# Routed expert tiles of an attention and expert layer: separate slots for row numbers and weights, token slots released by TensorE, and a sum of four rows as contiguous additions

### Which function is being tuned?

```python
def ffn(x, gate_w, gate_b, ..., w1_routed, w2_routed, w3_routed):   # x: 16 x 128 x 256
    scores = jax.nn.sigmoid(jnp.einsum('ed,btd->bte', gate_w, x)) + gate_b
    weights, indices = jax.lax.top_k(scores, 4)
    weights = weights / weights.sum(-1, keepdims=True)
    router_probs = (weights[..., None] * jax.nn.one_hot(indices, 16)).sum(-2)
    h1 = jnp.einsum('btd,edc->btec', x, w1_routed)
    h2 = jnp.einsum('btd,edc->btec', x, w3_routed)
    experts_out = jnp.einsum('btec,ecd->bted', silu(h1 * h2), w2_routed)
    routed_out = jnp.einsum('bted,bte->btd', experts_out, router_probs)
    return shared_out + routed_out
```

### What does the change do?

The tile `xt` keeps 8 slots and only the 256 values of a row. Weight and row number go to a new tile `meta` with 16 slots, loaded by a second DMA for each tile. An `xt` slot is loaded again once TensorE has transposed its tile; a `meta` slot once the results of the tile 16 earlier are stored. The loops over tiles go in steps of 16 instead of 8; there are still 80 tiles. The sum over the four rows of a token is an addition of rows 0, 1 to rows 2, 3 (512 columns into `yh`) and an addition of the two halves (256 columns), where a reduction read 1,024 columns with a stride; a `yg` slot is released after the first of these.

```diff
--- before.py
+++ after.py
@@ -38,8 +38,9 @@
 ROW = N + 2
 W13_DVE = 10
 TS = 8
-TILES = -(-((B * D * TOPK - E) // P + E) // TS) * TS
-LAST = TILES - TS
+LT = 2 * TS
+TILES = -(-((B * D * TOPK - E) // P + E) // LT) * LT
+LAST = TILES - LT
 YROWS = B * D * TOPK
 YSLOTS = 4
 OSLOTS = 4
@@ -164,12 +165,12 @@
             ("xtt", [P, 2, 2, 2 * P], F32R))
         w2_hi, tril, padrow = over(
             values_at, route_at, ("w2_hi", [P, 2, E, N], F32R), ("tril", [P, E, E], F32), ("padrow", [P, ROW], F32))
-        big, tab, h1, hu, hs, hst, ysb, xt = over(
+        big, tab, h1, hu, hs, hst, ysb, xt, meta = over(
             route_at, end_at, ("big", [P, E, E], F32), ("tab", [P, 10, E], F32),
             ("h1", [P, 2, HID], F32), ("hu", [P, 2, HID], F32), ("hs", [P, 2, 2 * P], F32),
             ("hst", [P, 2, 3, P], F32R),
-            ("ysb", [P, TS, N], F32), ("xt", [P, TS, ROW], F32))
-        yg, yo = over(keys_at, values_at, ("yg", [P, YSLOTS, TOPK, N], F32), ("yo", [P, OSLOTS, N], F32))
+            ("ysb", [P, TS, N], F32), ("xt", [P, TS, N], F32), ("meta", [P, LT, ROW - N], F32))
+        yh, yg, yo = over(keys_at, values_at, ("yh", [P, YSLOTS, 2, N], F32), ("yg", [P, YSLOTS, TOPK, N], F32), ("yo", [P, OSLOTS, N], F32))
 
         ident = cst_sb[:, C_ID:C_ID + P]
         iota16 = cst_sb[:, C_IOTA:C_IOTA + E]
@@ -253,6 +254,7 @@
         pad_ready = sem("pad_ready")
         pad_stored = sem("pad_stored")
         xt_loaded = [sem(f"xt_loaded{i}") for i in range(TS)]
+        meta_loaded = [sem(f"meta_loaded{i}") for i in range(LT)]
         xtt_ready = sem("xtt_ready")
         xtth_taken = sem("xtth_taken")
         xtt_taken = sem("xtt_taken")
@@ -383,15 +385,18 @@
             sp.wait_ge(plan_done, 1)
 
             def load_tile(i, k):
+                base = sp.value_load(tabi[1:2, bass.ds(i + k, 1)], min_val=0, max_val=SLOTS - P)
+                if past(i, TS - k):
+                    sp.wait_ge(xtt_ready, i + k - TS + 1)
+                sp.dma_start(xt[:, k % TS, :], xs[bass.ds(base, P), 0:N]).then_inc(xt_loaded[k % TS], 16)
                 if past(i):
-                    sp.wait_ge(y_stored[k], uses(i))
-                base = sp.value_load(tabi[1:2, bass.ds(i + k, 1)], min_val=0, max_val=SLOTS - P)
-                sp.dma_start(xt[:, k, :], xs[bass.ds(base, P), :]).then_inc(xt_loaded[k], 16)
-
-            for k in range(TS):
+                    sp.wait_ge(y_stored[k % TS], uses(i, k - TS))
+                sp.dma_start(meta[:, k, :], xs[bass.ds(base, P), N:ROW]).then_inc(meta_loaded[k], 16)
+
+            for k in range(LT):
                 load_tile(0, k)
-            with sp.Fori(TS, LAST + 1, TS) as i:
-                for k in range(TS):
+            with sp.Fori(LT, LAST + 1, LT) as i:
+                for k in range(LT):
                     load_tile(i, k)
 
             for k in range(TS):
@@ -399,7 +404,7 @@
 
             def load_choices(b, k):
                 if past(b):
-                    sp.wait_ge(yg_step, 2 * (b + k - YSLOTS) + 1)
+                    sp.wait_ge(yg_step, 3 * (b + k - YSLOTS) + 1)
                 sp.dma_start(yg[:, k], ys[bass.ds((b + k) * D * TOPK, D * TOPK), :].rearrange("(p k) n -> p k n", k=TOPK))\
                     .then_inc(yg_loaded[k], 16)
 
@@ -482,7 +487,8 @@
 
             for i in range(TILES):
                 pool.wait_ge(y_taken, i + 1)
-                pool.indirect_dma_start(ys, bass.IndirectOffsetOnAxis(ap=xt[:, i % TS, N + 1:N + 2].bitcast(U32), axis=0),
+                pool.wait_ge(meta_loaded[i % LT], 16 * (i // LT + 1))
+                pool.indirect_dma_start(ys, bass.IndirectOffsetOnAxis(ap=meta[:, i % LT, 1:2].bitcast(U32), axis=0),
                                         ysb[:, i % TS, :], None, bounds_check=YROWS - 1, oob_is_err=False).then_inc(y_stored[i % TS], 16)
 
         @block.scalar
@@ -631,15 +637,15 @@
                     if within(i, k):
                         silu(i, k)
 
-            tiles(0, range(-2, TS))
-            with act.Fori(TS, LAST - TS + 1, TS) as i:
-                tiles(i, range(TS))
-            tiles(LAST, range(TS + 1))
+            tiles(0, range(-2, LT))
+            with act.Fori(LT, LAST - LT + 1, LT) as i:
+                tiles(i, range(LT))
+            tiles(LAST, range(LT + 1))
 
 
             with act.Fori(0, B - OSLOTS + 1, OSLOTS) as b:
                 for k in range(OSLOTS):
-                    act.wait_ge(yg_step, 2 * (b + k) + 2)
+                    act.wait_ge(yg_step, 3 * (b + k) + 3)
                     act.dma_start(out[bass.ds(b + k, 1)].rearrange("o p n -> (o p) n"), yo[:, k]).then_inc(out_stored[k], 16)
             for i in range(OSLOTS):
                 act.wait_ge(out_stored[i], 16 * (B // OSLOTS))
@@ -1206,9 +1212,10 @@
 
             def take_y(i, k):
                 dve.wait_ge(y_ready, i + k + 1)
+                dve.wait_ge(meta_loaded[k % LT], uses(i, k, LT) + 16)
                 if past(i, TS - k):
                     dve.wait_ge(y_stored[k % TS], uses(i, k))
-                dve.tensor_scalar(ysb[:, k % TS, :], m_ps[k % 2][:, 0:N], xt[:, k % TS, N:N + 1], None, ALU.mult).then_inc(y_taken, 1)
+                dve.tensor_scalar(ysb[:, k % TS, :], m_ps[k % 2][:, 0:N], meta[:, k % LT, 0:1], None, ALU.mult).then_inc(y_taken, 1)
 
             def tiles(i, ks):
                 for k in ks:
@@ -1221,18 +1228,20 @@
                     if within(i, k - 2):
                         take_y(i, k - 2)
 
-            tiles(0, range(-2, TS))
-            with dve.Fori(TS, LAST - TS + 1, TS) as i:
-                tiles(i, range(TS))
-            tiles(LAST, range(TS + 2))
+            tiles(0, range(-2, LT))
+            with dve.Fori(LT, LAST - LT + 1, LT) as i:
+                tiles(i, range(LT))
+            tiles(LAST, range(LT + 2))
 
 
             def combine(b, k):
                 dve.wait_ge(yg_loaded[k], uses(b, slots=YSLOTS) + 16)
                 if past(b):
                     dve.wait_ge(out_stored[k], uses(b, slots=OSLOTS))
-                dve.tensor_reduce(yo[:, k, :], yg[:, k].rearrange("p k n -> p n k"), AX.X, ALU.add).then_inc(yg_step, 1)
-                dve.wait_ge(yg_step, 2 * (b + k) + 1)
+                dve.tensor_tensor(yh[:, k], yg[:, k, 0:2, :], yg[:, k, 2:4, :], ALU.add).then_inc(yg_step, 1)
+                dve.wait_ge(yg_step, 3 * (b + k) + 1)
+                dve.tensor_tensor(yo[:, k, :], yh[:, k, 0, :], yh[:, k, 1, :], ALU.add).then_inc(yg_step, 1)
+                dve.wait_ge(yg_step, 3 * (b + k) + 2)
                 dve.tensor_tensor(yo[:, k, :], yo[:, k, :], x_all[:, bass.ds(b + k, 1), :].rearrange("p o n -> p (o n)"), ALU.add)\
                     .then_inc(yg_step, 1)
 
```

### Where does the old version spend its time?

How to read it: one execution, slowest core, us unless ns; L and a number is a source line. 1 busy time by engine, 2 the same in 40 slices (tenths; PEclk the granted TensorE clock), 3 DMA queues, 4 the chain that set the end, 5 groups by cost and what they waited for, 6 DMA issues and landing times.

```text
span 690.9 us, 13835 instructions
## 1 busy us (share of the span) xinstructions
PE 537.2 (78%) x3618; PEld 388.8 (56%) x3618; DVE 492.5 (71%) x1296; ACT 343.1 (50%) x898; POOL 291.4 (42%) x309
## 2 busy tenths in 40 slices
PE   2158899999999999999999953079899989999100
PEld 1024556666666656666656521068888878888100
DVE  5057566788777785877875369967777767777597
ACT  1111466656566564666657675045565555655000
POOL 6543233455564455544233346804343434444200
PEclk9656799999999998999999975569999999999655
DMA  5144344445454454534521062423333333332595
GB/s 137 46 123 138 105 125 124 116 134 133 122 144 122 133 130 123 142 100 126 140 80 36 32 281 87 90 70 105 108 119 101 109 102 111 101 116 72 164 269 174
DMA packets 59118, 82.75 MB, mean 120 GB/s; under 512 B 7891, under 2 KB 50778, under 8 KB 58931
## 3 DMA queue, kind: packets, MB, share of 16 engines
q1 hardware_dynamic: 48691, 61.98, 31.4%
q0 software_dynamic: 6912, 16.86, 8.2%
q10 hardware_dynamic: 3456, 3.16, 1.5%
HBM read 47.67 MB, written 36.26 MB: 121 GB/s over the span
## 4 chain that ended last, share of the span: by engine, by line
DMA 37%; SPq 21%; PE 18%; DVE 12%; issue 7%; ACT 2%; POOL 1%; DVEq 0%; POOLq 0%; ACTq 0%
DMA stage<-hl 22%; SPq L324 8%; SPq L336 7%; DMA ys<-ysb,xt 6%; PE t_ps L868 4%; DVE yo L1234 4%; DMA xt<-xs 4%; DMA mstage<-nmt 4%; PE m_ps L891 3%; DVE tcol L1173 2%; PE s_ps L856 2%; PE o_ps L702 2%; PE t_ps L690 2%; PE m_ps L758 1%; SPq L345 1%
## 5 line engine op out<-in xcount | busy, mean ns | idle before, releaser
L942 DVE TENSOR_REDUCE nm<-s_ps 128x2 f32<-128x512 f32 x256 | 171.1, 682 | 73.3 <-PE s_ps L679 71.6
L517 ACT ACTIVATE pt<-t_ps 128x512 f32<-128x512 f32 x256 | 139.3, 599 | 65.3 <-PE t_ps L690 63.5
L485 POOL DMA_INDIRECT ys<-ysb,xt x80 | 78.2, 977 | 119.8 <-DVE ysb L1211 116.7
L679 PE MATMUL s_ps<-kbd,qs 96*128 96x512 f32 x256 | 107.2, 495 | 22.3 <-DMA kbd<-stage 15.6
L690 PE MATMUL t_ps<-qs,kbd 104*128 104x256 f32 x512 | 90.0, 295 | 9.4 <-ACT pt L517 4.6
L690 PEld LDWEIGHTS t_ps<-qs,kbd 104*128 104x128 f32 x512 | 77.4, 191 | 27.0 <-ACT pt L517 10.9
L702 PE MATMUL o_ps<-pt,vt 128*32 128x256 f32 x1024 | 82.5, 394 | 0.0
L868 PE MATMUL t_ps<-w_hi,xtt 128*128 x320 | 79.4, 330 | 1.8 <-DVE xtt L1190 1.8
L451 POOL DMA_INDIRECT xs<-rows,slotu x64 | 65.2, 1019 | 21.6 <-issue 17.5
L679 PEld LDWEIGHTS s_ps<-kbd,qs 96*128 96x128 f32 x256 | 46.4, 200 | 47.1 <-DVE nm L942 17.8
L891 PE MATMUL m_ps<-w_hi,hst 128*128 x240 | 68.2, 313 | 0.6 <-DVE hst L1204 0.6
(11 more groups left out here) (133 smaller groups left out, 1038.3 us busy)
## 6 DMA issues: line engine op xcount, KB each, us to landing
stage<-hl SPq DMA_DIRECT2D x96, 128.0 KB
xt<-xs SPq DMA_DIRECT2D x80, 129.0 KB, 2.1
yg<-ys SPq DMA_DIRECT2D x16, 512.0 KB, 4.9
qs<-stage SPq DMA_DIRECT2D x16, 384.0 KB
kbd<-stage SPq DMA_DIRECT2D x64, 96.0 KB
w_lo<-w SPq DMA_DIRECT2D x16, 352.0 KB, 8.9
w_lo<-w SPq DMA_DIRECT2D x1, 4096.0 KB, 13.3
x_all<-x SPq DMA_DIRECT2D x16, 128.0 KB, 2.1
```

What stands on the lines that cost most here:

```text
L485: pool.indirect_dma_start(ys, bass.IndirectOffsetOnAxis(ap=xt[:, i % TS, N + 1:N + 2].bitcast(U32), axis=0), ysb[:, i % TS, :], None, boun ...
L517: act.activation(pt[:, pair % 2, 2 * hh:2 * hh + 2, :].rearrange("p j n -> p (j n)"), t_ps[hh][:, :], ACT.Exp, scale=SCALE).then_inc(exp_d ...
L679: mm = pe.matmul(s_ps[hh][:, :], qs[0:QK, b % QSLOTS, g, c * P:(c + 1) * P], kbd[0:QK, b % QSLOTS, g, 2 * hh:2 * hh + 2, :].rearrange("p j ...
L942: dve.tensor_reduce(nm[:, b % 2, at:at + HG * NC + 1:HG * NC], s_ps[hh][:, :].rearrange("p (j n) -> p j n", j=2), AX.X, ALU.max, negate=Tr ...
```

### What were the times without the change?

| | before |
|---|---|
| Time, median of 3 runs (lowest to highest) | 696.19 us (695.56 to 696.66) |
| Profiled execution: its time, its span | 692.69 us, 690.9 us |
| TensorE busy | 537.2 us (78%) |
| VectorE busy | 492.5 us (71%) |
| GpSimd busy | 291.4 us (42%) |
| Expert tiles | about 455 to 642 us |
| Last stores land, first `yg` load begins | about 646.4 us |
| Combine stage | 649.9 us (first reduction) to 688.5 us (last addition) |
| Granted TensorE clock from 470 to 640 us, as share of full | 1.00 |
| DMA from 490 to 530 us: share of its engines' time, data moved | 0.37, 111 GB/s |
| DMA from 650 to 656 us | 0.99, 328 GB/s |
| DMA from 662 to 668 us | 1.03, 274 GB/s |
| Packets of all transfers; those under 512 B | 59,118; 7,891 |

### Did it help?

Run time went down by 3.4%.

| | before | after |
|---|---|---|
| Time, median (lowest to highest) | 696.42 us (695.56 to 697.37) | 673.54 us (668.91 to 673.78) |
| Span of the profiled execution | 690.9 us | 671.3 us |
| First hidden-layer matmul of the tiles | 454.8 us | 458.1 us |
| Tile stage, from there to the first `yg` load | 191.6 us (to 646.4) | 178.9 us (to 637.0) |
| Combine stage, first `yg` load to last addition's end | 42.1 us | 32.0 us |

The changed kernel is faster: ratio 0.9655, 95% interval 0.9612 to 0.9699. The profile places 12.7 us of the gain in the tile stage and 10.1 us in the combine stage. The attention stage, which the change leaves alone, ended 3.3 us later in this profile. Its end lies between 451.6 and 459.3 us in the profiles used here, with no order by what was changed. One kernel's profile fell in a slower state of the chip, and no figure is taken from that profile.

A forecast was written before the change was run, and what follows sets the result against it. The prediction took TensorE to bound the expert tiles and VectorE the combine stage after them. Gains of 13 us in the tiles and 7.5 us in the combine sum to 20.5 us, giving 675.5 us, range 668 to 683.

The forecast's parts named there:

- the ends of the range: Whole kernel: 27 us gained with no load wait left and VectorE's pace, 13 us with two thirds of the waits gone.
- the tile term: Expert tiles: 13 of the 14.7 us that TensorE's transposes waited for token loads taken as gained.
- the release as forecast: Expert tiles: token slots released by TensorE's own transpose, so loads are issued about seven tiles before their use.
- The feared delay by 128 extra pieces of 8 bytes for each tile: Expert tiles: small pieces delay stores and loads, TensorE waits, combine stays bound by transfers; 699 us, chance of slower 0.02.
- VectorE's pace in the combine stage: Combine stage: 0.70 us for the 512-column addition, about 1.75 us for a step, a gain of 0.6 us.
- The transfers as the limit there: Combine stage: 640 KB a step at 328 GB/s gives 2.0 us; 1.9 us taken, so 16 steps gain 7.5 us.
- The drain: After the tiles: the drain of the last stores was to stay as it is.

### Why was the prediction right in its sum, and where its steps failed?

The forecast was 675.5 us with a range of 668 to 683, from 13 us in the expert tiles and 7.5 us in the combine stage. The measured time was 673.54 us against 696.42, ratio 0.9655 (0.9612 to 0.9699): 22.9 us less. Its arithmetic is loose in places: 696.19 less 20.5 is 675.7, and the ends of the range don't come out of the parts named for them. All waits of 14.7 us and VectorE's pace (16 x 0.62 = 9.9 us) make 24.6 us, not 27; two thirds of the waits and a combine step of 2.0 us make 9.8 + 5.9 = 15.7 us, not 13.

**The main cause.** Two stages that follow each other were each shortened by its own part of the change. The tile stage went from 191.6 to 178.9 us, because TensorE no longer waited for token loads that had hung on the store of an earlier tile: such waits fell from 11.0 us to none. The combine stage went from 42.1 to 32.0 us, because VectorE read its operands in order. The tile part alone took 680.99 us (ratio 0.9771), the new sum alone 686.99 us (ratio 0.9865). The two gains add to 3.6%, and both together measured 3.45%.

**The size of the tile term: close, and partly by luck.** The forecast took 13 us of the transposes' 14.7 us of waiting. But 3.7 us of these belong to the first two loads, ahead of the first hidden-layer matmul, which nothing hides, and after the change that wait was 4.2 us. Within the stage 11.0 us could go, all of them went, and the stage gained 12.7 us. Some 0.8 us more come from TensorE's clock, which the forecast did not have: it stood at half (0.50) for the first 5.23 us of the stage before and for 3.58 us after, and at half the six hidden-layer matmuls of a tile took 2.12 us, at full 0.96. The other 0.9 us aren't placed.

**What took the waits away: the release as forecast, and a hand-over that it overlooked.** The forecast named one thing, the release of token slots by TensorE instead of by the store, and expected a load to start about seven tiles before its use. That is what the trace shows: from the ninth tile on a load started 6.3 to 16.8 us before its transposes, median 14.6 us or 6.8 tiles of 2.15 us, where it had been 2.6 us. What the forecast left out is the time between the store's landing and the load. It summed a store of 2.39 us and a load of 2.07 us, but in the rows that it read the store lands at 581.85 us and the load starts at 582.68 us. In those 0.83 us the queue reads the tile's row number into a register and works out the address. The diff moves that read ahead of the wait, and the gap is then 0.16 us. The chain of the kernel before passes through twelve such hand-overs, ten of 0.81 to 0.96 us and two of 3.6 and 3.8 us with a turn of the queue's loop in them, so 12 x 0.65 = 7.8 us was to be had, if TensorE stood waiting at all of them. That one swap in the kernel before gave a ratio of 0.9809 (0.9764 to 0.9855), as much as the whole tile part (0.9771, 0.9700 to 0.9841) within the intervals.

How much is due to each depends on the order in which they are added. With the release by the store put back in the changed kernel the stage was 184.4 us, so on top of the early read the release gave 5.5 us; 4.1 us of this are waits, and about 1 us is TensorE's clock, which stood at half for the first 5.7 us of the stage instead of 3.6. Four kernels with early read and release by the store had stages of 183.2 to 188.7 us, mean 185.7; three with the late read had 191.6 to 193.0, mean 192.4; three with the release by TensorE, all with the early read, had 178.8 to 180.8, mean 179.5. So the early read gave about 6.7 us, and the release on top of it about 6.2 us. The release by TensorE with the late read was not run. As the loads of the changed kernel start at least 6.3 us ahead of their use and need about 2.1 us to land, 0.65 us more would hardly reach TensorE: the release alone may well be worth nearly the whole 12.7 us, and this is argued and not shown.

**The slots and the small loads: of no account.** The sixteen slots for weights and row numbers were not needed: with eight the kernel took 672.72 us (ratio 0.9646), because the token loads then still start one tile earlier in the order than before. Its waits were 1.5 us, with loads 3.0 us ahead of their use. The feared delay by 128 extra pieces of 8 bytes for each tile did not come. There were 19,411 packets under 512 B instead of 7,891, the DMA share from 490 to 530 us rose from 0.37 to 0.45, and the profile shows no instruction of VectorE or GpSimd that waited for the small loads. The longer loop steps were in the diff too and gained nothing alone (ratio 1.0017, 0.9972 to 1.0061).

**VectorE's pace in the combine stage: near.** The forecast estimated 0.70 us for the addition of 512 columns, measured 0.68, and 1.75 us for a step at VectorE's pace. Most steps without a wait took 1.63 us, as the gaps were smaller than estimated; the mean of 1.78 us includes waits for output slots.

**The transfers as the limit there: the step that failed.** The forecast held that 328 GB/s, the best stretch before, would keep a step of 640 KB near 2.0 us, and so took 1.9. After the change the same transfers ran at 342 to 398 GB/s and VectorE set the pace, with 1.8 us of waiting for free output slots in all. The term was 10.1 us, not 7.5. The rate before had been what VectorE's pace asked for: 640 KB in 2.42 us is 271 GB/s, and stretches of 6 us showed 266 to 328. It was no limit, though the DMA share stood at 1.03.

**Why the new sum is faster.** It is the order of reading, not the kind of instruction. The old reduction read each group of four values 1,024 bytes apart and took 1.88 us; a reduction of as many values in the order of memory took 1.21 us, and its combine stage 32.7 us against 32.0 with the two additions (0.68 and 0.42 us). That a slot is released after the first addition already was not tried apart; in neither kernel did VectorE wait for a load of the four rows after the first. The Trainium skill ("SBUF — State Buffer", section "Door 1: The DMA port swizzle", on cachelines) says that reads in SBUF are fast as long as they stay in a line of 16 bytes, four fp32 values, and that each access to a new line costs more. The two durations agree with its direction; how large a line is no run here shows.

**The drain: as forecast.** From the start of the last hidden-layer matmul to the first `yg` load passed 7.8 us before and after.

**What stays open.** How much the early read and the steps of sixteen give when together: the stage took 188.7 us with the early read alone, in the longest of its runs, and 183.2 us with the steps too, once each, while the whole times had ratios of 0.981 and 0.982. Kernels that differ only in the combine stage had tile stages up to 1.4 us apart, so single profiles don't settle differences of 2 or 3 us. Open as well is what the release by TensorE gives with the late read.

### To carry to other kernels

Where a queue waits for a semaphore and then issues a transfer, everything between the wait and the issue (register reads, address arithmetic) is part of the hand-over and is paid at each one on the critical chain: put it ahead of the wait. When a chain of rows is summed, the gaps between its rows belong to the sum. Release a buffer by its last reader, not by the end of the work that began with it; data with a longer life (a weight, a row number) go into slots of their own, and one step of slack may be all that is missing. A high DMA share may be the pace that the consumer asks for: before taking it as a limit, divide the bytes of a step by its time.

### What did the runs show of the hardware?

- SyncE's hand-over with a register read from SBUF between wait and DMA took 0.81 us (ten of twelve in the kernel before 0.81 to 0.96), without it 0.16 us; the read itself takes 0.27 us, its arithmetic and the gaps between these instructions the rest.
- A turn of the loop in SyncE's queue took 1.53 us (520.42 to 521.95 us in the kernel before), 1.09 us of it with nothing that the chain can name:

```profile
520.59 0.23 issue
520.82 0.04 SPq L393
520.86 1.09 issue
521.95 0.05 SPq L388
```

  The Trainium skill ("Runtime: NRT & Kernel Launch", section "Instruction fetch mechanics") says that a taken branch to code outside the two pages held must wait for that page to be fetched. The row agrees with such a stall, but doesn't show its cause. Four turns instead of nine changed nothing that could be measured (1.0017).
- VectorE's fp32 reduction of 128x1,024 to 128x256 took 1.88 us at a stride of 1,024 bytes and 1.21 us in order, a difference of 0.65 ns for each value read.
- The share of busy DMA time was 1.03 at 274 GB/s and 1.04 at 398 GB/s, for the same transfers of the combine stage: it doesn't tell what rate is left. Why it stood so high at the lower rate no run shows.
